# Another order of a head's jobs in an attention and feed-forward kernel

## What was changed

The number of jobs stays the same, and so does what each computes. A head's own query block 2 moves from the head before into its slots 0 and 1, and its block 3 from slots 0 and 1 to slots 2 and 3. The first feed-forward tile moves from slots 2 to 5 into 4 to 7, the next head's query block 0 from 6 and 7 to 8 and 9, the second tile into 10 to 13, and the next head's query block 1 to 14 and 15. The rotations stand in slots 0, 2, 4 and 10 (before: 0, 2, 8 and 12), and the ternary steps of the odd tiles between them. For head 0, query block 2 is still projected before slot 0, but block 3 in slots 2 and 3. Tile 14 is made ternary before slot 0 in place of tile 10. In the last head slot 6 had no main job; now every slot has one, and the output blocks begin one slot later. The loads move with the jobs; of the two loads for `ao_first`, the one of 8 chunks moves to slot 8 of the last head.

```diff
--- before.py
+++ after.py
...
 NEG = -1.0e9
 SCALE = 1.0 / 16.0
 NU = H * NT
-E0 = NU - 5
+E0 = NU - 4
 N_EARLY = 16
-NSLOT = NU + 11
+NSLOT = NU + 12
 
 
 def host_constants():
...
         _job(("K", _tt // 4 - 1, _tt % 4), "a")
 for _m in range(4):
     _job(("K", 3, _m), "a")
-for _tb in range(3):
+for _tb in range(2):
     for _half in range(2):
         _job(("Q", 0, _tb, _half), "a")
     if _tb == 0:
         for _k in range(4):
             _job(("KP", _k), "a")
-_job(("Q", 0, 3, 0), "a")
+_job(("Q", 0, 2, 0), "a")
 _job(("CM",), "v")
-for _tb in range(3):
+for _tb in range(2):
     _job(("QP", 0, _tb), "v")
-_job(("Q", 0, 3, 1), "a")
+_job(("Q", 0, 2, 1), "a")
 N_A = len(JOBS)
 
 
...
         return None
     h, qt, g, j = unit(s)
     if h == H - 1:
-        if qt in (4, 5):
-            return ("Q", h, 3, qt - 4)
-        k = qt if qt < 4 else qt - 3 if 7 <= qt < 11 else None
-    elif qt < 2:
-        return ("Q", h, 3, qt) if h else None
-    elif g == 0:
-        k = j - 2
-    elif j < 2:
-        k = 2 * g + j
-    else:
-        return ("Q", h + 1, g - 1, j - 2)
-    return None if k is None else ("F", 2 * h + k // 4, k % 4)
+        if qt < 8:
+            return ("Q", h, 2 + qt // 4, qt % 2) if qt % 4 >= 2 else ("F", 2 * h, qt // 4 * 2 + qt % 2)
+        return "F", 2 * h + 1, qt - 8
+    if qt < 4:
+        return ("Q", h, 2 + qt // 2, qt % 2) if h or qt >= 2 else None
+    if qt < 8:
+        return ("F", 2 * h, qt - 4)
+    if 10 <= qt < 14:
+        return ("F", 2 * h + 1, qt - 10)
+    return ("Q", h + 1, int(qt >= 14), qt % 2)
 
 
 def rope_at(s):
...
     if s >= NU:
         return None
     h, qt, g, j = unit(s)
-    if qt == (2 if h < H - 1 else 6):
-        return (h, 3)
-    if j == 0 and g >= 2 and h < H - 1:
-        return (h + 1, g - 2)
-    if qt == 0 and h >= 1:
-        return (h, 2)
-    return None
+    if h == H - 1:
+        tb = {0: 1, 4: 2, 8: 3}.get(qt)
+    else:
+        tb = {0: 1, 2: 2, 4: 3}.get(qt)
+        if qt == 10:
+            return (h + 1, 0)
+    return None if tb is None or (h == 0 and tb == 1) else (h, tb)
 
 
 def end_job(s):
...
     return ("QP",) + pair if pair else None
 
 
-EARLY = (2, 4, 6, 0, 8, 10)
+EARLY = (2, 4, 6, 0, 8, 14)
 ORDER = EARLY + tuple(o for o in range(NT) if o not in EARLY)
 TNO = {o: n for n, o in enumerate(ORDER)}
 WF_HOME = {o: 0 for o in range(NT)}
-WF_HOME.update({4: 1, 0: 1, 10: 2})
+WF_HOME.update({4: 1, 0: 1, 14: 2})
 TERN_HOME = {o: 0 for o in range(NT)}
-TERN_HOME.update({6: 1, 8: 2, 10: 1})
+TERN_HOME.update({6: 1, 8: 2, 14: 1})
 STORED = [o for o in EARLY if o != 0]
 
 
...
     h, qt, _, _ = unit(s)
     if h == H - 1:
         return (2 * h + 1, qt - 1) if qt <= 4 else None
-    if 1 <= qt <= 5:
-        return 2 * h + 1, qt - 2
-    if 8 <= qt <= 12 and h < H - 1 and 2 * h + 2 not in EARLY:
-        return 2 * h + 2, qt - 9
+    if qt in (0, 1, 3, 5, 6):
+        return 2 * h + 1, (0, 1, 3, 5, 6).index(qt) - 1
+    if 10 <= qt <= 14 and 2 * h + 2 not in EARLY:
+        return 2 * h + 2, qt - 11
     return None
 
 
...
     if s >= NU or unit(s)[0] == H - 1:
         return None
     h, qt, _, _ = unit(s)
-    if qt in (6, 7):
-        return None if 2 * h + 2 in EARLY else (2 * h + 2, qt - 6)
-    return {13: (2 * h + 3, 0), 14: (2 * h + 3, 1)}.get(qt)
+    if qt in (7, 8):
+        return None if 2 * h + 2 in EARLY else (2 * h + 2, qt - 7)
+    first = 12 if 2 * h + 2 in EARLY else 14
+    return (2 * h + 3, qt - first) if qt in (first, first + 1) else None
 
 
 def tern_turn(s):
...
     if s >= NU:
         return None
     h, qt, _, _ = unit(s)
-    return 2 * h + 1 if qt == (6 if h < H - 1 else 5) else 2 * h + 2 if qt == 14 and h < H - 1 else None
+    if h == H - 1:
+        return 2 * h + 1 if qt == 6 else None
+    return 2 * h + 1 if qt == 8 else 2 * h + 2 if qt == (14 if 2 * h + 2 in EARLY else 15) else None
 
 
 def kept(h, g):
...
     TURNED.append((_who, _c[_who]))
 
 
-ROPES = [("k", tb, kv) for tb in range(4) for kv in range(2)] + [("q", 0, tb) for tb in range(3)]
+ROPES = [("k", tb, kv) for tb in range(4) for kv in range(2)] + [("q", 0, tb) for tb in range(2)]
 for _s in range(NU):
     if rope_at(_s):
         ROPES.append(("q",) + rope_at(_s))
-R_A = 12
+R_A = 11
 LAST_A = [max(n for n in range(N_A) if BANK[n] == b) for b in range(4)]
 ROPE = {key: r for r, key in enumerate(ROPES)}
 
...
         cmn = over("cmn", T, BF16, "eg1")
 
         aoT = over("aoT", 3 * NCH * 512, BF16, "xnT")
-        ao_first = [over("aoT0a", 8 * 512, BF16, "wf"), over("aoT0b", 8 * 512, BF16, "wq")]
+        ao_first = [over("aoT0a", 8 * 512, BF16, "wq"), over("aoT0b", 8 * 512, BF16, "wf")]
 
         def ao_chunk(tb, c):
 
...
 
             def turn_tern(o):
                 if o in STORED:
-                    sp.wait_ge(d_tl, 16 * (o // 2))
+                    sp.wait_ge(d_tl, 16 * (sorted(STORED).index(o) + 1))
                 else:
                     sp.wait_ge(v_q, 5 * TNO[o] + 5)
                 if o >= 1:
...
             for q in range(2):
                 load_wf(8, q)
             for q in range(2):
-                load_wf(10, q)
+                load_wf(14, q)
             store_tern(8)
             for q in range(2):
                 load_wf(1, q)
             copied(gp, JOB[("KP", 3)])
             gp.dma_start(out=kp_dram, in_=kprow[0:H, :]).then_inc(d_kp, 16)
-            store_tern(10)
+            store_tern(14)
             for s in range(NSLOT):
                 if s >= 1 and main_job(s - 1) and main_job(s - 1)[0] == "F":
                     store_y(F_NO[main_job(s - 1)])
...
                 if s >= NU:
                     continue
                 h, qt, _, _ = unit(s)
-                if qt in (2, 3) and h + 1 < H:
+                if qt in (4, 5) and h + 1 < H:
                     gp.wait_ge(p_job, JOB[("Q", h, 3, 1)] + 1)
-                    for q in range(2 * qt - 4, 2 * qt - 2):
+                    for q in range(2 * qt - 8, 2 * qt - 6):
                         load_wq(h + 1, q)
                 if tern_load(s):
                     load_wf(*tern_load(s))
-                if qt == 9 and 2 * h + 2 in STORED:
+                if qt == 11 and 2 * h + 2 in STORED:
                     gp.wait_ge(d_qf, 16 * (2 * h + 2))
                     if h == 0:
                         for k in range(3):
...
                     gp.wait_ge(v_q, 5 * NT)
                     for k in range(2):
                         gp.wait_ge(d_ao[k], 16 * stores_before(H - 1, 0))
+                    gp.dma_start(out=ao_first[1][:, 0:6 * 512].rearrange("p (c t) -> p c t", t=512),
+                                 in_=ao_dram[0][:, 8:14, :]).then_inc(d_aoA[0], 16)
+                if h == H - 1 and qt == 8:
+                    gp.wait_ge(p_job, JOB[("Q", h, 3, 1)] + 1)
                     gp.dma_start(out=ao_first[0][:].rearrange("p (c t) -> p c t", t=512),
                                  in_=ao_dram[0][:, 0:8, :]).then_inc(d_aoA[0], 16)
-                if h == H - 1 and qt == 6:
-                    gp.wait_ge(p_job, JOB[("Q", h, 3, 1)] + 1)
-                    gp.dma_start(out=ao_first[1][:, 0:6 * 512].rearrange("p (c t) -> p c t", t=512),
-                                 in_=ao_dram[0][:, 8:14, :]).then_inc(d_aoA[0], 16)
-                pieces = {9: (1, 0), 10: (1, 1), 14: (2, 0), 15: (2, 1)}
+                pieces = {10: (1, 0), 11: (1, 1), 14: (2, 0), 15: (2, 1)}
                 if h == H - 1 and qt in pieces:
                     load_heads(*pieces[qt])
             store_early(N_EARLY - 1)
...
                     m = pe.matmul(o[0:H, :], dirs[:, 8 + 8 * kv:16 + 8 * kv], kT[:, k0:k0 + 512],
                                   start=kv == 0, stop=kv == KVH - 1)
                 m.then_inc(p_job, 1)
-            for tb in range(1, 3):
-                for half in range(2):
-                    q_part(("Q", 0, tb, half), 0, NCH)
-            q_part(("Q", 0, 3, 0), 0, NCH)
+            for half in range(2):
+                q_part(("Q", 0, 1, half), 0, NCH)
+            q_part(("Q", 0, 2, 0), 0, NCH)
             pe.wait_ge(v_cm, 2)
             o = open_job(JOB[("CM",)])
             for i, src in enumerate((cmx, cmn)):
...
                     m = pe.matmul(o[:, lo:lo + H], src[0:H, qt * 128:(qt + 1) * 128], ident[0:H, 0:H],
                                   start=True, stop=True)
             m.then_inc(p_job, 1)
-            for tb in range(3):
+            for tb in range(2):
                 qp_job(("QP", 0, tb))
-            q_part(("Q", 0, 3, 1), 0, NCH)
+            q_part(("Q", 0, 2, 1), 0, NCH)
 
             def scores(u):
                 h, qt, g, j = unit(u)
...
 
             rope(("q", 0, 0))
             for k in range(2):
-                ternary(10, k)
+                ternary(14, k)
 
             copied(ve, JOB[("KP", 3)])
             ve.tensor_tensor_scan(cmx[0:H, :], kprow[0:H, :], kprow[0:H, :], -3.0e38, ALU.max, ALU.max
                                   ).then_inc(v_cm, 1)
```

(16 more changed lines are left out.)

## The program it belongs to

```python
xn = _layernorm(x, axis=-1)                     # x: (8, 2048, 2048)
x = x + attn(xn, Wq, Wk, Wv, Wo, head_scales) + ffn(xn, weight, bias)

# attn: H, KVH, DH = 8, 2, 256; q and k are rotated (rope), k and v shared by 4 heads
scores = where(causal, q @ k.T * DH ** -0.5, NEG)
out = softmax(scores) @ v
qp = einsum('bhtd,hd->bht', q[..., :3], dirs);  kp = einsum('bhsd,hd->bhs', k[..., :3], dirs)
geo = where(causal, qp[..., :, None] * kp[..., None, :], NEG)
out = out + head_scales * (softmax(geo) @ v - out)
return out @ Wo

# ffn: ternary weights
threshold = 0.7 * mean(abs(w), axis=-1)
q = where(w > threshold, 1, where(w < -threshold, -1, 0))
return einsum('bsi,oi->bso', xn, q) + bias
```

## The kernel as it stood

| what | value |
|---|---|
| time, median of 3 | 1181.45 us (1181.34 to 1183.54) |
| profiled execution | 1183.33 us, span of its slowest core 1181.8 us |
| spans of the cores | 1154.6 to 1181.8 us |
| TensorE busy | 1064.6 us, 90% of the span |
| VectorE busy | 751.2 us, 64% |
| ScalarE busy | 542.9 us, 46% |
| DMA | 192.27 MB, mean 163 GB/s |
| chain that ended last | PE 72%, DVE 9%, DMA 7%, issue 7% |

### Its profile

The page is one execution under the profiler, slowest core; times in us unless marked ns, Lnnn a source line. Parts: engine busy times, 40 slices in busy tenths (PEclk is TensorE's granted clock), DMA queues, the critical chain, the costliest instruction groups (busy, mean ns, idle before and its releaser), DMA issues.

```text
span 1181.8 us, 18566 instructions; the slowest of 8 cores (1154.6 to 1181.8 us)
## 1 busy us (share of the span) xinstructions
PE 1064.6 (90%) x5416; PEld 504.5 (43%) x5416; DVE 751.2 (64%) x1558; ACT 542.9 (46%) x1111; POOL 160.5 (14%) x295
## 2 busy tenths in 40 slices
PE   2699999799999999999999989999995639999996
PEld 1354444344444444444444444444442314444442
DVE  2668667788788788788788778788784401211111
ACT  2445522577576576477477566576564300000000
POOL 0100010111111111111111111201110102121111
PEclk9799999899999999999999999999997859999998
DMA  9787243858958958968888968957688998995541
GB/s 209 215 247 204 92 126 90 158 126 174 174 126 169 179 128 172 175 126 173 174 155 182 191 133 178 170 147 145 158 192 129 147 168 160 234 240 165 155 151 72
DMA packets 228435, 192.27 MB, mean 163 GB/s; under 512 B 184552, under 2 KB 184680, under 8 KB 226288
## 3 DMA queue, kind: packets, MB, share of 16 engines
q1 hardware_dynamic: 200112, 99.79, 44.5%
q0 software_dynamic: 28224, 91.28, 30.9%
HBM read 124.41 MB, written 43.55 MB: 142 GB/s over the span
## 4 chain that ended last, share of the span: by engine, by line
PE 72%; DVE 9%; DMA 7%; issue 7%; SPq 2%; ACT 1%; DVEq 0%; ACTq 0%; POOL 0%; POOLq 0%
PE ps_j L782 16%; PE ps_t L782 13%; PE ps_s L928 7%; PE ps_t L890 6%; PE ps_s L872 4%; PE ps_s L873 4%; PE ps_j L928 4%; PE ps_t L928 4%; PE ps_s L782 3%; DMA ptb<-es 3%; PE ps_j L890 3%; PE ps_s L768 3%; SPq L533 2%; DVE nmx L1153 2%; PE ps_j L906 2%
## 5 line engine op out<-in xcount | busy, mean ns | idle before, releaser
L1153 DVE TENSOR_REDUCE nmx<-ps_s 128x1 f32<-128x128 f32 (+15 forms) x128 | 165.0, 1289 | 66.3 <-PE ps_s L875 66.3
L1264 ACT ACTIVATE eg<-kpb,nmg,qp 128x128 bf16<-128x128 bf16 (+14 forms) x120 | 149.1, 1242 | 43.1 <-DVE es L1167 41.5
L872 PE MATMUL ps_s<-kT,qT 128*128 128x512 bf16 (+2 forms) x320 | 112.8, 353 | 32.2 <-ACT es L1277 31.0
L782 PE MATMUL ps_j<-xnT,qf 128*128 128x512 bf16 x528 | 119.3, 379 | 0.0
L782 PE MATMUL ps_j<-xnT,wq 128*128 128x512 bf16 x496 | 115.7, 388 | 0.0
L782 PE MATMUL ps_t<-xnT,qf 128*128 128x512 bf16 x496 | 113.2, 382 | 0.0
L1277 ACT ACTIVATE es<-ps_s,nmx 128x1024 bf16<-128x1024 f32 x64 | 71.4, 1115 | 89.2 <-DVE nmx L1153 73.0
L873 PE MATMUL ps_s<-kT,qT 128*128 128x512 bf16 (+2 forms) x320 | 109.5, 354 | 0.0
L1167 DVE TENSOR_TENSOR es<-es,eg 128x128 bf16<-128x128 bf16 (+15 forms) x128 | 92.9, 726 | 13.7 <-DVE es L1164 0.5
L782 PE MATMUL ps_t<-xnT,wq 128*128 128x512 bf16 x448 | 101.3, 379 | 0.0
L1282 ACT ACTIVATE es<-ps_s,nmx 128x128 bf16<-128x128 f32 (+3 forms) x64 | 47.5, 742 | 109.9 <-DVE nmx L1153 91.6
(11 more groups left out here) (224 smaller groups left out, 1733.7 us busy)
## 6 DMA issues: line engine op xcount, KB each, us to landing
xy<-XT SPq DMA_DIRECT2D x64, 256.0 KB, 4.6
y_dram<-xy POOLq DMA_DIRECT2D x64, 256.0 KB, 5.2
xt<-X SPq DMA_DIRECT2D x15, 1024.0 KB, 6.4
wf<-WF POOLq DMA_DIRECT2D x26, 512.0 KB, 7.8
yb<-y_dram SPq DMA_DIRECT2D x48, 256.0 KB, 5.7
OUTT<-yb POOLq DMA_DIRECT2D x48, 256.0 KB, 3.9
wq<-WQ POOLq DMA_DIRECT2D x32, 256.0 KB, 9.0
ao_dram<-ao POOLq DMA_DIRECT2D x56, 128.0 KB, 4.3
```

Source lines behind the costliest of these rows:

```text
L782: m = pe.matmul(o, weight(c), xnT[:, x:x + 512], start=c == 0, stop=c == NCH - 1)
L872: pe.matmul(o, q0, kT[:, k0:k0 + w], start=True, stop=False)
L1153: ve.reduce_max(nmx[s % 2][:], ps_s[:, b0:b0 + (s % NT + 1) * 128], AX.X, negate=True).then_inc(v_mx, 1)
L1264: ac.activation(e[:, 0:kl - 128], kpb[h % 2][:, 0:kl - 128], AF.Exp, bias=nmg[:, s:s + 1], scale=qp[:, s:s + 1], accum_out=sm[:, 3:4])
```

## Forecast, written ahead of the run

TensorE was taken to bound the kernel where the change acts. Opening and end sum to about -2 us (5.5 - 3.45), the interior gives back 2, the last head adds 1: predicted 1178.5 us, from 1168 to 1190.

## Measured

Slower: a run takes 2.4% more time than it did.

The changed kernel takes 1213.2 us (median of 4 runs, 1206.74 to 1221.03); the kernel before takes 1182.49 us beside it. The ratio is 1.024, with a 95% interval of 1.0151 to 1.0329: slower, by 1.5 to 3.3%, so that a loss of over 2% is likely and not settled. Some executions of any kernel here, slow ones, have a lower granted clock on the cores of one die or of both, and every ratio and time of a whole kernel here is of the others alone.

What follows compares the result with a forecast made beforehand.

Steps and rivals of the forecast that it cites:

- the order could give back idle time only: Whole kernel: TensorE's block count stays, so only waiting can be won, 1.6 us in one whole head.
- Earlier start: Opening: two query blocks (6.9 us) leave, 0.7 to 2 us turns idle, so slot 0 starts about 5.5 us earlier.
- The empty slot of the last head: Slot 6 of the last head: filling it with a block costs about nothing, as TensorE stood about 3 us there.
- One rotation fewer in the wide slots: Interior: one rotation instead of two per head; at most 1.6 us per head over seven heads, 2 us counted in all.
- The last head and what follows: End: last block costs 3.45 us; moved 1 MB load and later feed-forward stores add 1 us, with a wide spread.
- The strongest way to the slower side: Last head: transposes queue behind moved load and SyncE's wait, stall grows 10 us, time 1189 us; slower by over 0.2%: 0.32.

## Afterwards

### Why the prediction was wrong

The main cause of the 2.4%: the new order moved the transpose of an odd tile's weights on SyncE's queue from slot 6 of a head to slot 8. In heads 4 and 5 GpSimd issues three 512 KB loads there, two for the raw weights of the even tile and one of WO, all within 1.2 us of that transpose in head 4 and 1.7 in head 5, and loads and transpose held each other up. Before, the WO load came about 10 us behind it in both heads, and the raw-weight loads of head 5 1.8 and 9.6 us behind it; head 4 had none. The transpose landed after 17.7 us instead of 5.0 (slowest core, head 4; 15.2 to 27.0 instead of 5.0 to 5.3 over the cores), and the transposes of the joined softmax, behind it on the same queue, are used in slot 10, only two slots on. TensorE waited 9.3 us there at once (7.0 to 18.6 over the cores), and slot 10 took 20.2 us in head 4 and 16.3 in head 5 instead of 5.2 and 6.6. With the raw-weight loads cut to 32 columns slot 10 took 11.3 and 10.4 us. With the WO load moved one slot further as well it took 6.8 us in both heads, and the kernel was as fast as before (ratio 0.9978, 0.9934 to 1.0021).

The Trainium skill, page "DMA: Bandwidth & Descriptors", section "Queues, rings and completion order", says that each DMA engine takes the queues that have work in turn, a whole packet at a time. What the trace shows fits it: in the 25 us around the stall the queue with the transposes moved 1.97 MB in 6089 packets and the queue with the loads 1.99 MB in 572, so by that rule the first needs about ten times as many turns for the same bytes. That is an estimate, and it takes a packet of the profile for one of the page's. No run here counted the turns.

Point by point:

- The forecast that the order could give back idle time only was the step that failed. It counted TensorE's blocks and the waits of an undisturbed head, and said that at most 1.6 us per head could change, 2 us in all. Heads 1 to 3, which have none of these loads, did stay near (89.0, 87.9, 87.9 us before; 88.3, 88.3, 88.0 after). But heads 4 to 6 grew by 14.0, 10.0 and 3.0 us. The forecast never laid the moved weight transpose beside the loads of heads 4 and 5, and so put this wait at nothing. It had looked for just this meeting, transposes behind a moved load, but in the last head alone.
- Earlier start: 5.5 us were forecast from taking two query blocks (6.9 us) out of the opening, with 0.7 to 2 us turning idle; slot 0 starts 3.5 us earlier (201.7 to 198.2). TensorE now waits 2.2 us for the second scan and 1.1 instead of 0.7 us for a rotation, and the last block of the opening takes 6.14 instead of 5.29 us, which together leaves about the 3.5. The direction was right, the term 2 us too large.
- The empty slot of the last head was to cost nothing once filled: it went from 5.1 to 4.3 us on every core. Right.
- One rotation fewer in the wide slots was to help. Slots 8 and 12 of head 3 shortened by 1.3 and 2.0 us and slots 10 and 14 grew by 1.6 and 2.0, so the new order moved time between slots and gave nothing there. What share the rotation has was not tried.
- The last head and what follows were put at 3.45 us for the output block plus 1 us. Added core by core, head 7 and all behind it went from 340.6 to 346.5 us (medians), 5.9 us more, so this term was near. TensorE's wait for the last transposes grew from 24.2 to 29.8 us; what share of it the moved 1 MB load has was not tried.
- Not in the forecast at all: the start of a head behind one that makes an even tile. The raw weights of the next odd tile wait for the last ternary step of the even tile, now in slot 14 instead of 12. Their second half is then issued only 3.0 us after head 5 starts, behind a store in GpSimd's queue, where both halves used to be issued 10 us or more ahead. The threshold pass that needs them moved from slot 1 to slot 0 of the next head. ScalarE waited 7.0 us there, and slots 1 and 2 of heads 5 and 6 grew together by 5.4 and 5.1 us. With tile 10 made early again, so that head 4 has no even tile, the two slots of head 5 took 8.9 us instead of 15.1. This stall is a smaller part of the loss: it was still there in the kernel that was as fast as before, in which head 6 took 97.1 us instead of 92.4.
- The choice of the early tile, 14 instead of 10, showed no harm by itself: put alone into the old order it gave a ratio of 1.0006 (0.992 to 1.0091). In the new order the old choice is no cure either: with tile 10 early, and the WO load as the only one in slot 8 of head 4, slot 10 still took 16.7 us and the ratio was 1.0242 (1.0111 to 1.0372).
- The strongest way to the slower side was forecast at 1189 us, by transposes that queue behind a moved load: the right mechanism in the wrong head. The range ended at 1190, 23 us under what came.

What stays open: how near the two must be. In the kernel before, head 5 has a raw-weight load 1.8 us behind its weight transpose, and the transpose lands after 5.1 to 7.6 us. A WO load 1.2 us ahead of it in the same slot made it 10.3 to 17.2. In slot 8 of head 4 one WO load made it 10.3 to 12.7 when it stood 1.2 us behind, with two cut loads beside it, and 11.4 to 21.6 when it stood 0.5 us behind. Whether the time between them, the order, or the length of the neighbouring transposes decides was not tried, nor why the cores differ so much. In slot 14 of head 6 another weight transpose took 15.1 us to land on the slowest core and the slot 14.7, but 8.8 to 13.1 us on the others, and the same transpose takes 9.5 to 11.9 in heads 1 to 3; this was not taken apart.

How much the distance to the use counts is open as well. With the WO load put 1.2 us ahead of the transpose in the old order, head 4 lost only 2.4 us, but head 5 lost 5.7, mostly in slot 8, where TensorE waited for the late weights themselves.

### What to carry to other kernels

When jobs change places, lay the DMA queues of the new order side by side, slot by slot, and for each head apart: a head with extra loads can stall where its neighbours do not. Keep large loads some us away from a transpose with many small packets (here 9 us cost nothing, and one load within 1.2 us cost 4 to 10 us of slot 10), and keep that transpose away from its own use and from the use of whatever stands behind it in its queue. The nearness of the loads decides how late it lands, and the distance to the use seems to decide how much of that the busiest engine sees. The waits of the old order tell what can be won, not what can be lost.

### What was not expected of the hardware

One 512 KB load was issued 0.5 us after a weight transpose of the same size, the only load there (a store of 256 KB is issued beside the transpose in every head). Over the eight cores the load took 8.2 to 20.7 us to land and the transpose 11.4 to 21.6. Apart from each other they take 8.0 to 9.1 us (the load in head 4 of the kernel before) and 5.4 to 6.3 us (the transpose in head 3 of the kernel that had the pair), in sum 13.4 to 15.4. So the transpose, first in time, gains nothing from it, and on six of the eight cores it took longer than both would one after the other.
